# Vision tower on eight cores: the value weights asked for from GpSimd's DMA queue instead of SyncE's

**Trace summary.** The page is one execution under the profiler, slowest core; times in us unless marked ns, Lnnn a source line. Parts: engine busy times, 40 slices in busy tenths (PEclk is TensorE's granted clock), DMA queues, the critical chain, the costliest instruction groups (busy, mean ns, idle before and its releaser), DMA issues.

```text
span 462.2 us, 11303 instructions; the slowest of 8 cores (458.0 to 462.2 us)
## 1 busy us (share of the span) xinstructions
PE 391.0 (85%) x4556; PEld 291.9 (63%) x4556; DVE 135.4 (29%) x391; ACT 122.7 (27%) x445; POOL 29.0 (6%) x84
## 2 busy tenths in 40 slices
PE   0999989889976898998668889996889899979875
PEld 0999876565644566776445667764556577656674
DVE  4000110123220348520001477300014592101494
ACT  1021021116220256121002473211113732111561
POOL 0000000001000001100010020000100200100030
PEclk9999999989997999999879999999789999999858
DMA  7999999999999999999999999999999999992000
GB/s 198 346 296 359 327 341 324 346 330 344 330 334 336 336 329 341 337 334 335 331 339 337 338 324 336 338 332 335 341 328 341 344 329 337 332 330 82 1 1 9
DMA packets 23229, 138.72 MB, mean 300 GB/s; under 512 B 2805, under 2 KB 3530, under 8 KB 14602
## 3 DMA queue, kind: packets, MB, share of 16 engines
q1 hardware_dynamic: 22224, 137.09, 88.8%
q10 hardware_dynamic: 954, 0.89, 0.7%
HBM read 137.58 MB, written 0.40 MB: 299 GB/s over the span
## 4 chain that ended last, share of the span: by engine, by line
PE 42%; DMA 42%; DVE 6%; ACT 3%; issue 3%; POOL 2%; SPq 1%; ACTq 0%; POOLq 0%
DMA ring<-in_wkq 40%; PE ps_w L449 15%; PE ps_kq L449 11%; PE ps_o L449 8%; PE ps_v L449 3%; DMA ring<-in_w3t 2%; PE ps_mix L449 2%; DVE work L1112 2%; PE ps_att L449 2%; ACT d_stack L887 1%; PE ps_att L579 1%; SPq L434 1%; DVE work L1104 1%; DVE work L1122 1%; POOL d_part L1207 1%
## 5 line engine op out<-in xcount | busy, mean ns | idle before, releaser
L449 PE MATMUL ps_kq<-ring,xring 128*8 128x96 f32 (+1 forms) x2328 | 126.0, 294 | 36.4 <-DMA ring<-in_wkq 36.1
L449 PEld LDWEIGHTS ps_kq<-ring,xring 128*8 128x8 f32 (+1 forms) x2328 | 93.5, 112 | 56.2 <-issue 48.7
L449 PE MATMUL ps_v<-ring,xring 128*64 128x192 f32 x744 | 81.6, 341 | 1.1 <-DMA ring<-in_wv 1.1
L1017 DVE TENSOR_TENSOR kT_sb<-ps_att,p 96x256 f32<-96x256 f32 x32 | 13.5, 421 | 171.3 <-PE ps_att L579 171.3
L449 PEld LDWEIGHTS ps_v<-ring,xring 128*64 128x64 f32 x744 | 45.5, 137 | 22.7 <-issue 16.0
L449 PE MATMUL ps_o<-wout,work 128*128 128x192 f32 (+1 forms) x240 | 43.0, 345 | 0.9 <-DVE work L1122 0.5
L896 ACT ACTIVATE work<-ps_w,neglam 128x128 f32<-128x128 f32 (+1 forms) x120 | 32.4, 349 | 23.7 <-DVE work L1104 23.4
L449 PEld LDWEIGHTS ps_o<-wout,work 128*128 128x128 f32 (+1 forms) x240 | 33.9, 178 | 3.6 <-DVE work L1122 1.9
L1112 DVE TENSOR_TENSOR_SCAN work<-work 128x544 f32<-128x544 f32 (+5 forms) x35 | 33.4, 955 | 1.1 <-ACT work L896 1.0
L825 ACT ACTIVATE probT<-ps_att 128x16 f32<-128x16 f32 x32 | 5.9, 183 | 100.2 <-PE ps_att L449 100.1
L814 ACT ACTIVATE prob<-ps_att,smax 40x64 f32<-40x64 f32 x32 | 9.9, 309 | 80.7 <-DVE smax L1028 80.5
(11 more groups left out here) (160 smaller groups left out, 349.1 us busy)
## 6 DMA issues: line engine op xcount, KB each, us to landing
ring<-in_wkq SPq DMA_DIRECT2D x64, 1152.0 KB, 28.1
ring<-in_wv SPq DMA_DIRECT2D x63, 576.0 KB, 27.2
xring<-in_x SPq DMA_DIRECT2D x16, 768.0 KB, 28.8
ring<-in_w3t SPq DMA_DIRECT2D x3, 768.0 KB, 12.0
work<-in_w2t SPq DMA_DIRECT2D x1, 2304.0 KB, 20.3
wout<-in_w1t SPq DMA_DIRECT2D x1, 2304.0 KB, 27.2
wout<-in_wout SPq DMA_DIRECT2D x1, 2304.0 KB, 24.9
ring<-in_w SPq DMA_DIRECT2D x1, 576.0 KB, 6.4
```

The costliest lines, as they stand in the source:

```text
L449: return nc.tensor.matmul(o, l, r, start=start, stop=stop, skip_group_check=True)
L1017: v.tensor_tensor(kT_sb[:, :, :, :].rearrange("p h e c -> p (h e) c"), ps_att[0:DH, 0:256].rearrange("p (i c) -> p i c", c=NB), bk[:, n, : ...
```

**Timings so far.**

| what | value |
|---|---|
| time, median of three runs | 466.43 us |
| profiled execution: span, slowest core (all cores) | 462.2 us (458.0 to 462.2) |
| TensorE busy | 391.0 us, 85% |
| GpSimd busy | 29.0 us, 6% |
| data moved | 138.72 MB, of it 137.09 MB on SyncE's queue |
| DMA in the 40 slices of the span | at 9 tenths or more in 35, 82 GB/s and less in the last 4 |
| chain that ended last | TensorE 42%, DMA 42% |

**Reference program.**

```python
flat = x.reshape(b_, 3, ND, P, ND, P).transpose(0, 2, 4, 1, 3, 5).reshape(b_, N, INF)   # 64, 64, 768
q = jnp.einsum('bnf,nfd->bnd', flat, Wq) + bq         # Wq, Wk, Wv: 64 x 768 x 192
k = jnp.einsum('bnf,nfd->bnd', flat, Wk) + bk
v = jnp.einsum('bnf,nfd->bnd', flat, Wv) + bv
scores = jnp.einsum('bnd,cnd->nbc', q, k) / jnp.sqrt(jnp.float32(ATT))
attn = jnp.einsum('nbc,cnd->bnd', jax.nn.softmax(scores, axis=-1), v)
ln = (attn - mu) / jnp.sqrt(var + EPS) * ln_g + ln_b
att = ln + flat @ p1_w + p1_b
h = att @ w0 + b0; h = h @ w1 + b1; h = h @ w2 + b2; h = h @ w3 + b3; h = h @ w4 + b4
h = jax.nn.softmax(h + att @ p2_w + p2_b, axis=2)
...
a = a_t * h + b_t; y = h * c                          # scan over 65 tokens, 192 x 16 states
...
acc_i32 = jnp.matmul(x_int8, weight_t, preferred_element_type=jnp.int32)
```

**Patch.** SyncE keeps the loads of the images and of the key and query weights. The loads of the value weights go to GpSimd: those of pairs 0 and 1 after `w0` has landed, those of pair 2 after the fold's product, and each later one at the place in ORDER of the last value products of the pair three back, behind a wait for them.

```diff
         @block.sync
         def _(sp):
-            def load_values(n):
-                if n >= RING:
-                    sp.wait_ge(v_done, n - RING + 1)
-                at = (n % RING * 3 + 2) * PIECE
-                for i in range(2):
-                    chunks = 2 if n == NPAIR - 1 and i == 1 else KT // 2
-                    sp.dma_start(ring[:, at + i * PIECE // 2:at + i * PIECE // 2 + chunks * 2 * D],
-                                 a["wv"][n, i][:, 0:chunks * 2 * D]).then_inc(v_loaded[n % RING][i], 16)
-                if n == NPAIR - 1:
-                    sp.dma_start(ring[:, at + PIECE - 2 * D:at + PIECE],
-                                 a["wv"][n, 1][:, 2 * 2 * D:]).then_inc(last_values_loaded, 16)
...
-            for n in range(NPAIR + 1):
-                if n < NPAIR and n % 2 == 0:
+            for n in range(NPAIR):
+                if n % 2 == 0:
...
-                if n < NPAIR:
-                    if n == RING - 1:
-                        sp.wait_ge(fold_ps, KT)
-                    elif n >= RING:
-                        sp.wait_ge(kq_done, n - RING + 1)
-                    for i in range(2):
-                        at = ((n % RING) * 3 + i) * PIECE
-                        sp.dma_start(ring[:, at:at + PIECE], a["wkq"][n, i]).then_inc(kq_loaded[n % RING][i], 16)
-                if n not in (0, RING):
-                    load_values(n - 1)
+                if n == RING - 1:
+                    sp.wait_ge(fold_ps, KT)
+                elif n >= RING:
+                    sp.wait_ge(kq_done, n - RING + 1)
+                for i in range(2):
+                    at = ((n % RING) * 3 + i) * PIECE
+                    sp.dma_start(ring[:, at:at + PIECE], a["wkq"][n, i]).then_inc(kq_loaded[n % RING][i], 16)
                 if n == RING - 1:
                     sp.wait_ge(fold_ps, 3 * KT)
                     sp.dma_start(wout[:, :, :], a["wout"]).then_inc(wout_loaded, 16)
-                    sp.wait_ge(weff_ps, 1)
-                    load_values(n)
...
         def _(pool):
             p = nc.gpsimd
 
+            def load_values(n):
+                if n >= RING:
+                    pool.wait_ge(v_done, n - RING + 1)
+                at = (n % RING * 3 + 2) * PIECE
+                for i in range(2):
+                    chunks = 2 if n == NPAIR - 1 and i == 1 else KT // 2
+                    pool.dma_start(ring[:, at + i * PIECE // 2:at + i * PIECE // 2 + chunks * 2 * D],
+                                 a["wv"][n, i][:, 0:chunks * 2 * D]).then_inc(v_loaded[n % RING][i], 16)
+                if n == NPAIR - 1:
+                    pool.dma_start(ring[:, at + PIECE - 2 * D:at + PIECE],
+                                 a["wv"][n, 1][:, 2 * 2 * D:]).then_inc(last_values_loaded, 16)
...
                 if step == "fold":
                     setup()
+                    pool.wait_ge(w0_loaded, 16)
+                    load_values(0)
+                    load_values(1)
+                    pool.wait_ge(weff_ps, 1)
+                    load_values(2)
                 elif step == "kq" and i == 0 and n % 2 == 0:
                     keep_own(n)
                     keep_own(n + 1)
+                elif step == "v" and i == 2 and n + RING < NPAIR:
+                    load_values(n + RING)
```

**Outcome.** The edit cost 0.93% of the run time.

The changed kernel took 470.49 us in the median of four runs (469.83 to 470.54, and one at 480.68 us with a lower granted clock on one die, which the ratio leaves out); the kernel before took 466.24 us beside it. The ratio is 1.0093, with a 95% interval of 1.0059 to 1.0127: slower by 4.3 us. The profiled execution of the changed kernel took 469.83 us, and its span is 468.3 us on the slowest core, 465.4 to 468.3 over the eight.

What follows compares the result with a forecast made beforehand. The prediction took the stretch from 12 to 416 us as bound by data: 466.4 us plus 1.4 for later last key and query weights, nothing for the rate, about 467.8 us; range 464 to 473 us for eight cases in ten.

Steps and rivals of the forecast that it cites:

- the change removes no byte and the DMA engines have no gap: From 12 to 416 us the 16 DMA engines move about 335 GB/s without a gap; no byte is removed: 466.4 + 0 us.
- the stretch: The loading from 12 to 416 us, which the change touches; claimed bound by data, not by the order of requests.
- a request which goes out sooner only joins a queue of 27 us: In the loading stretch, value requests going out a few microseconds sooner only join the 27 us queue; nothing gained on the path.
- the last half of the key and query weights, if values overtake it, lands with the last data: End of loading: second half lands at about 423.6 us instead of being used from 418.2, up to 5.4 us later; 1.4 counted.
- turns in proportion to packet size: At the end of loading, engines take the queues' packets in turn, key and query packets twice as large; loss near 0.
- nothing is added for the rate: Over the loading, 0 us for a changed data rate, since no row shows what a second queue does.
- a rate lower by 1%: Case of a lower data rate during the loading, which would give 470.4 us.
- The rival that a second queue raises the rate: Over 400 us of loading, packets overlap better: half a per cent more rate, 2 us, 464.4 us; chance of faster 0.28.
- GpSimd's work: Issuing 64 transfers and their waits in GpSimd's order; it has time (29.0 us busy), so nothing is added on the path.

**Why the prediction was right in direction and too small in size.**

**The cause.** The changed kernel is slower because its value weights, on a queue of their own, overtake the key and query weights that TensorE needs first. They landed 15.6 us after the request where they took 27.2 in one queue, while the key and query weights took 27 to 28 us either way; data arrived at nearly the same rate, and TensorE could do less with them. On one chip the kernel before took 463.29 us, the changed one 469.17, and the changed one with GpSimd's own copies moved ahead of its waits 468.75; with, in addition, the values of only the last two pairs of 32 put back behind the key and query weights on SyncE's queue, it took 465.91 us; the data ended no sooner, so this part is shown to be the order's. With those of the last 16 pairs put back it was, on another chip, at 1.0008 of the kernel before (interval 0.9984 to 1.0032); the changed kernel was not run on that chip, where the data arrived more slowly, so that ratio alone doesn't show the whole loss to be the order's. With the value loads on ScalarE's queue instead of GpSimd's the kernel lost as much (1.0097) at a rate of 335.8 GB/s.

**That the change removes no byte and the DMA engines have no gap: right.** 138.72 MB moved before and after, and DMA stayed busy to the end of the loads. **That the stretch is therefore bound by data and not by the order in which it is asked for: wrong.** The data came at nearly the same rate and the kernel was slower.

**That a request which goes out sooner only joins a queue of 27 us: wrong for the values.** It held for one queue. Their own queue is shorter, and they were there after 15.6 us. The Trainium skill's page "DMA: Bandwidth & Descriptors", under "SWDGE vs HWDGE vs iDMA", says that each DMA engine takes turns between its internal queues. The traces agree in that neither queue waits for the other to run dry; the share that each gets is read from the landing times alone.

**That the last half of the key and query weights, if values overtake it, lands with the last data, up to 5.4 us later: right, and the term was mis-sized.** I took a quarter of it, 1.4 us, because turns in proportion to packet size, with a loss near 0, seemed as likely. The landing times, 15.6 us for values and 27.3 for keys and queries, don't bear that out. On one chip that half was used from 416.3 us before the change and from 421.2 us after, means of eight cores: 5.0 us, nearly all of the 5.4. TensorE waited for it on six of the eight cores. The landing alone is not worth all of that: with the values of the last two pairs put back the half was still used 2.6 us later than before, by the lag told below. The prediction was 467.8 us and the measured time 470.49; on the chip of these two traces the loss was 5.9 us (463.29 to 469.17).

**What the prediction left out: the lag before the end.** It looked for a loss in the last pairs' landing only, and put the order in all earlier pairs at nothing because the rate stays. With the last two pairs put back, TensorE no longer waited for the last weights at all and the kernel was still 2.6 us slower than before. Between 62 and 390 us it issued 3685 matmuls (mean of the cores) in the kernel before, 3579 in the changed one and 3570 with the last two pairs put back, 3% fewer on 0.3% less data. The lag is not built up bit by bit. In the first pair of traces the key and query products of pair 2 were ready at the same moment, 78.2 us; those of pair 4 came at 108.4 instead of 98.7 us, and those of pair 29 at 405.1 instead of 396.5. That fits a stock that is filled once: values that lie in the ring ahead of need are bytes that the key and query weights didn't get. With the last 16 pairs put back the lag shrank from 10.1 us at pair 4 to 3.9 us at pair 29, counted against the kernel before on another chip: it is worked off once the order is right.

**That nothing is added for the rate: nearly right.** The rate fell from 336.0 to 334.9 GB/s on one chip, and the data ended about 0.8 us later by the bytes left after 415 us. That is about what it explains of 5.9 us, and why two queues are 0.3% slower stays open. In the first pair of traces the drop was 0.6%. The prediction also said that a rate lower by 1% would give 470.4 us; that this nearly meets the measured 470.49 is chance.

**The rival that a second queue raises the rate: refuted.** The Trainium skill says in "DMA: Bandwidth & Descriptors", under "Issuing engines are not separate DMA queues", that transfers started by several engines share the same 16 DMA engines and that only issue time is saved. The case agrees: in both pairs of traces two queues had the lower rate, and putting the value loads on ScalarE's queue instead gave 1.0097 of the kernel before.

**GpSimd's work, which the prediction called harmless: nearly so.** GpSimd was busy for 61.4 us instead of 29.0, 34.0 of them issuing the value loads, and still idle most of the time. The new 1.8 us wait of the last own product for GpSimd's copies is real in the trace, but with the copies moved ahead of the waits the kernel took 468.75 us against 469.17, within the noise: TensorE waited for weights instead.

Open is whether the order accounts for all of the loss: the kernel with the last 16 pairs put back was not run on a chip where the changed kernel was measured. Asking for the values one pair later on GpSimd's queue took 470.63 us (1.0172 of the kernel before). It gave most of the lag back, with the products of pair 29 at 399.3 us, but TensorE then waited 18.6 us for values and 14.6 for keys and queries on the slowest core.

**What to carry to other kernels.**

When a kernel is bound by transfers, the order in which the bytes land counts beside the rate: one queue lets them land in the order of need, and a second queue lets the ones that are needed later overtake. Before splitting a stream, ask what lands last and how much work stands behind it, and read the progress of the consuming engine at a fixed moment rather than the total of its waits, which was 36.1 us on the slowest core both times. If a second queue is wanted for another reason, keep the last transfers in one queue, and expect a lag from the moment the second queue starts to run ahead. Here the first half of the value stream on a second queue cost nothing measurable, on one chip with slower data.

**What was not expected of the hardware.**

Median time to landing on the second queue was 15.6 us on GpSimd's and 16.1 us on ScalarE's, nearly the same for the two kinds of queue, beside 27 us on SyncE's. The value queue holds 1152 KB for each 2304 KB of key and query weights, but it empties sooner than in proportion. And with both queues full the total rate was 0.3% (336.0 to 334.9, on one chip) and 0.6% (335.9 to 333.8, in the first pair of traces) below that of one queue; with ScalarE's as the second queue, on another chip, it was 335.8.
